# Storing a layer's output also as columns, so that the next layer need not turn it

### What is the reference?

```python
def sage_conv(x, src, dst, W_l, b_l, W_r, n_nodes):
    agg = segment_sum(x[src], dst)
    cnt = segment_sum(ones, dst)
    return (agg / maximum(cnt, 1)[:, None]) @ W_l.T + b_l + x @ W_r.T

h = relu(sage_conv(x, ...));  x1 = layernorm(x + sage_conv(h, ...))

# attention on x1
ex = exp(alpha - amax[dst])                      # one score per edge and head
out = segment_sum((v[src] + e) * ex / denom[dst], dst)
x_r = x1 @ Wskip + bskip
beta = sigmoid(concat([out, x_r, out - x_r]) @ Wbeta)
h = x1 + beta * x_r + (1 - beta) * out           # then a norm over the nodes, an FFN, a residual
```

### What was edited?

sage2_phase turns each finished tile of x1 (xo) back to columns with four transposes into a PSUM bank, ScalarE copies that bank to SBUF (xoT), and SP stores it to a new scratch x1T, beside the store of rows. The turning of tile t comes at the end of TensorE's step t + 5. The bank is the one that the overflow rows used alone before. attn_phase loads its tile of x1 straight from x1T into xT, now a ring of five, and its transposes and ScalarE copy of x1 are gone; the freed bank gives the other transposed tile (pO) two banks. Two of the four message windows of a tile are now issued by ScalarE, between its copy and its sigmoid.

```diff
@@ -744,7 +744,7 @@
...
     NT = TILES
-    WR, XR, HR, OHR, YR = 4, 4, 4, 3, 3
+    WR, XR, HR, OHR, YR = 4, 4, 4, 3, 4
     ctx = ExitStack()
...
@@ -773,7 +773,7 @@
...
         pR = [ps("prow_" + "abc"[q], [P, NB, D]) for q in range(3)]
-        pover = ps("pover", [P, D])
+        pX = ps("pxo", [P, TILE])

...
@@ -783,7 +783,10 @@
...
         rstd_made, shift_ready, out_ready = sem("rstd_made"), sem("shift_ready"), sem("out_ready")
-        over = Overflow(nc, C, "sage2", sb, sem, pover[:, :], D, C.big[0:B3, :], B2, 0, 2)
+        over = Overflow(nc, C, "sage2", sb, sem, pX[:, 0:D], D, C.big[0:B3, :], B2, 0, 2)
+        xoT = sb("xoT", [P, 3, TILE])
+        back_ps, xoT_ready = sem("back_ps"), sem("xoT_ready")
+        xoT_out = [sem(f"xoT_out{k}") for k in range(3)]
         block = ctx.enter_context(nc.Block())
...
@@ -801,14 +804,22 @@
...

+            def store_features(t):
+                sp.wait_ge(xoT_ready, t + 1)
+                sp.dma_start(C.x1T[:, t * TILE:(t + 1) * TILE], xoT[:, t % 3, :]).then_inc(xoT_out[t % 3], 16)
+
             nodes(0)
...
             over.sync(sp)
-            for t in range(2, NT + 6):
+            for t in range(2, NT + 8):
                 if t < NT:
                     nodes(t)
-                if t >= 6:
+                if 6 <= t < NT + 6:
                     store(t - 6)
+                if t >= 8:
+                    store_features(t - 8)
+            for k in range(3):
+                sp.wait_ge(xoT_out[k], 16 * ((NT - 1 - k) // 3 + 1))
             for k in range(YR):
...
@@ -849,14 +860,26 @@
...

+            def back(t):
+                pe.wait_ge(out_ready, t + 1)
+                if t:
+                    pe.wait_ge(xoT_ready, t)
+                else:
+                    pe.wait_ge(over.done, 1)
+                for b in range(NB):
+                    mm = T.transpose(pX[:, b * P:(b + 1) * P], xo[:, t % YR, b, :], C.ident[:, :])
+                mm.then_inc(back_ps, 1)
+
             sums(0)
-            for t in range(NT + 1):
+            for t in range(NT + 5):
                 if t + 1 < NT:
...
                     product(t)
-                if t >= 1:
+                if 1 <= t <= NT:
                     turn(t - 1)
+                if t >= 5:
+                    back(t - 5)

...
@@ -881,16 +904,25 @@
...
                     act.wait_ge(out_in[k], 16 * (t // YR))
+                    act.wait_ge(back_ps, t - YR + 1)
                 for b in range(NB):
...

+            def read_back(t):
+                act.wait_ge(back_ps, t + 1)
+                if t >= 3:
+                    act.wait_ge(xoT_out[t % 3], 16 * (t // 3))
+                S.activation(xoT[:, t % 3, :], pX[:, :], ACT.Copy).then_inc(xoT_ready, 1)
+
             read(0)
-            for t in range(NT + 3):
+            for t in range(NT + 6):
+                if t >= 6:
+                    read_back(t - 6)
                 if t + 1 < NT:
                     read(t + 1)
-                if t >= 3:
+                if 3 <= t < NT + 3:
                     apply(t - 3)
...
@@ -1333,7 +1365,7 @@
...
     AW = D + HEADS + 1
-    WR, XR, HR, OHR, TR = 4, 3, 4, 4, 3
+    WR, XR, HR, OHR, TR = 4, 5, 4, 4, 3
     ctx = ExitStack()
...
@@ -1347,51 +1379,55 @@
...
         win = sb("win", [P, WR, NB, AW])
-        xin = sb("xin", [P, XR, NB, D])
         oh = sb("oh", [P, OHR, NB, P])
...
         outT = sb("outT", [P, TR, TILE])
-        xT = sb("xT", [P, TR, TILE])
+        xT = sb("xT", [P, XR, TILE])
         sumT = sb("sumT", [P, TR, TILE])
...
         pagg = [ps("pagg_" + "ab"[q], [P, NB, 2 * P]) for q in range(2)]
-        pO, pX, pS, pG = ps("pout", [P, TILE]), ps("px", [P, TILE]), ps("pskip", [P, TILE]), ps("pgate", [P, TILE])
+        pO = [ps("pout_" + "ab"[q], [P, TILE]) for q in range(2)]
+        pS, pG = ps("pskip", [P, TILE]), ps("pgate", [P, TILE])

...
         den_made, rden_made, outr_ready, deg_made = sem("den_made"), sem("rden_made"), sem("outr_ready"), sem("deg_made")
-        out_ps, x_ps, skip_ps, gate_ps = sem("out_ps"), sem("x_ps"), sem("skip_ps"), sem("gate_ps")
-        outT_ready, xT_ready, sum_ready = sem("outT_ready"), sem("xT_ready"), sem("sum_ready")
+        out_ps, skip_ps, gate_ps = sem("out_ps"), sem("skip_ps"), sem("gate_ps")
+        outT_ready, sum_ready = sem("outT_ready"), sem("sum_ready")
         beta_ready, dif_ready, gain_ready, h_ready = sem("beta_ready"), sem("dif_ready"), sem("gain_ready"), sem("h_ready")
...

+        def load_messages(eng, t, first, last):
+            k = t % WR
+            starts = nc.values_load_multi_w_load_instructions(
+                C.ptr[0:1, NB * t + first:NB * t + last], engines=(eng.engine,), min_val=0, max_val=EROWS + P * (OV - 1))[1]
+            for b in range(first, last):
+                eng.dma_start(win[:, k, b, :], C.msga[ds(starts[b - first], P), :]).then_inc(win_in[k], 16)
+
         @block.sync
...
             def windows(t):
-                k = t % WR
                 if t >= WR:
                     sp.wait_ge(agg_done, t - WR + 1)
-                starts = nc.values_load_multi_w_load_instructions(
-                    C.ptr[0:1, NB * t:NB * (t + 1)], engines=(sp.engine,), min_val=0, max_val=EROWS + P * (OV - 1))[1]
-                for b in range(NB):
-                    sp.dma_start(win[:, k, b, :], C.msga[ds(starts[b], P), :]).then_inc(win_in[k], 16)
+                load_messages(sp, t, 0, NB // 2)

...
                 if t >= XR:
-                    sp.wait_ge(x_ps, t - XR + 1)
-                sp.dma_start(xin[:, k, :, :], rows_tile(C.x1, t)).then_inc(x_in[k], 16)
+                    sp.wait_ge(gate_ps, t - XR + 1)
+                    sp.wait_ge(sum_ready, t - XR + 1)
+                sp.dma_start(xT[:, k, :], C.x1T[:, t * TILE:(t + 1) * TILE]).then_inc(x_in[k], 16)

...
@@ -1411,10 +1447,10 @@
...
                 pool.wait_ge(outT_ready, t + 1)
-                pool.wait_ge(xT_ready, t + 1)
+                pool.wait_ge(x_in[t % XR], 16 * (t // XR + 1))
                 if t >= 1:
                     pool.wait_ge(h_ready, t)
-                nc.gpsimd.tensor_tensor(sumT[:, q, :], outT[:, q, :], xT[:, q, :], ALU.add).then_inc(sum_ready, 1)
+                nc.gpsimd.tensor_tensor(sumT[:, q, :], outT[:, q, :], xT[:, t % XR, :], ALU.add).then_inc(sum_ready, 1)

...
@@ -1435,29 +1471,23 @@
...
             def turn(t):
+                pe.wait_ge(outr_ready, t + 1)
+                if t >= 2:
+                    pe.wait_ge(outT_ready, t - 1)
+                for b in range(NB):
+                    mm = T.transpose(pO[t % 2][:, b * P:(b + 1) * P], outr[:, t % 2, b, :], C.ident[:, :])
+                mm.then_inc(out_ps, 1)
+
+            def products(t):
+                q = t % TR
                 pe.wait_ge(x_in[t % XR], 16 * (t // XR + 1))
                 if t:
-                    pe.wait_ge(xT_ready, t)
-                for b in range(NB):
-                    mm = T.transpose(pX[:, b * P:(b + 1) * P], xin[:, t % XR, b, :], C.ident[:, :])
-                mm.then_inc(x_ps, 1)
-                pe.wait_ge(outr_ready, t + 1)
-                if t:
-                    pe.wait_ge(outT_ready, t)
-                for b in range(NB):
-                    mm = T.transpose(pO[:, b * P:(b + 1) * P], outr[:, t % 2, b, :], C.ident[:, :])
-                mm.then_inc(out_ps, 1)
-
-            def products(t):
-                q = t % TR
-                pe.wait_ge(xT_ready, t + 1)
-                if t:
                     pe.wait_ge(dif_ready, t)
-                T.matmul(pS[:, :], C.wsk[:, :], xT[:, q, :], start=True, stop=True).then_inc(skip_ps, 1)
+                T.matmul(pS[:, :], C.wsk[:, :], xT[:, t % XR, :], start=True, stop=True).then_inc(skip_ps, 1)
                 pe.wait_ge(outT_ready, t + 1)
...
                     pe.wait_ge(beta_ready, t)
-                T.matmul(pG[:, :], C.gw[:, 1, :], xT[:, q, :], start=True, stop=False)
+                T.matmul(pG[:, :], C.gw[:, 1, :], xT[:, t % XR, :], start=True, stop=False)
                 T.matmul(pG[:, :], C.gw[:, 0, :], outT[:, q, :], start=False, stop=True).then_inc(gate_ps, 1)
...
@@ -1476,20 +1506,23 @@
...
                 q = t % TR
-                act.wait_ge(x_ps, t + 1)
+                act.wait_ge(out_ps, t + 1)
                 if t >= TR:
...
                     act.wait_ge(gate_ps, t - TR + 1)
-                S.activation(xT[:, q, :], pX[:, :], ACT.Copy).then_inc(xT_ready, 1)
-                act.wait_ge(out_ps, t + 1)
-                if t >= TR:
                     act.wait_ge(dif_ready, t - TR + 1)
-                S.activation(outT[:, q, :], pO[:, :], ACT.Copy).then_inc(outT_ready, 1)
-
+                S.activation(outT[:, q, :], pO[t % 2][:, :], ACT.Copy).then_inc(outT_ready, 1)
+
+            act.wait_ge(over.done, 1)
+            for t in range(WR):
+                load_messages(act, t, NB // 2, NB)
             read(0)
...
                     read(t + 1)
+                if t + WR < NT:
```

(21 more changed lines are left out.)

### What did one profiled run look like?

How to read it: one execution, slowest core, us unless ns; L and a number is a source line. 1 busy time by engine, 2 the same in 40 slices (tenths; PEclk the granted TensorE clock), 3 DMA queues, 4 the chain that set the end, 5 groups by cost and what they waited for, 6 DMA issues and landing times. The chain is left out here.

```text
span 5222.0 us, 69477 instructions
## 1 busy us (share of the span) xinstructions
PE 4151.1 (79%) x18116; PEld 2796.4 (54%) x18116; DVE 2979.5 (57%) x10134; ACT 2067.6 (40%) x5016; POOL 2975.4 (57%) x3075
## 2 busy tenths in 40 slices
PE   2566767767998499989999799998898856666777
PEld 2344444444555366644444377776788833435665
DVE  4333357761222799955555433332677779985676
ACT  0122234441111233345555455554222257773444
POOL 0677677767775133322222365553777667766776
PEclk9788889896777799999999899999999977766666
DMA  9677767762221566644444355554899967765555
GB/s 320 161 210 209 219 180 212 209 188 56 55 55 44 188 171 172 176 125 145 143 144 145 117 159 163 163 163 136 271 308 310 290 181 209 210 189 136 157 159 146
DMA packets 1146046, 913.22 MB, mean 175 GB/s; under 512 B 147201, under 2 KB 1005212, under 8 KB 1145657
## 3 DMA queue, kind: packets, MB, share of 16 engines
q1 hardware_dynamic: 1012745, 663.81, 42.9%
q0 software_dynamic: 94288, 206.16, 14.6%
q10 hardware_dynamic: 38624, 38.82, 2.4%
HBM read 572.26 MB, written 361.84 MB: 179 GB/s over the span
## 5 line engine op out<-in xcount | busy, mean ns | idle before, releaser
L1229 POOL DMA_INDIRECT ga_win<-scratch_big,c_idx x392 | 372.3, 950 | 246.5 <-issue 96.4
L1229 POOL DMA_INDIRECT gb_win<-scratch_big,c_idx x392 | 382.1, 975 | 128.3 <-issue 119.6
L621 POOL DMA_INDIRECT sa_win<-scratch_big,c_idx x392 | 372.4, 950 | 127.1 <-issue 115.9
L1229 POOL DMA_INDIRECT gc_win<-scratch_big,c_idx x392 | 372.2, 950 | 125.9 <-issue 117.1
L1229 POOL DMA_INDIRECT sb_win<-scratch_big,c_idx x392 | 371.9, 949 | 125.9 <-issue 117.0
L1229 POOL DMA_INDIRECT po_win<-scratch_big,c_idx x392 | 371.7, 948 | 125.2 <-issue 113.3
L2592 POOL TENSOR_TENSOR ff_small<-ff_small,ff_half_pow 128x4 f32<-128x4 f32 x98 | 98.8, 1008 | 540.1 <-DVE ff_small L2560 540.1
L1417 POOL TENSOR_TENSOR at_sumT<-at_outT,at_xT 128x512 f32<-128x512 f32 x98 | 151.8, 1549 | 408.5 <-DVE at_hT L1549 304.9
L1675 PE MATMUL ga_prow<-c_wg,ga_h1T 128*128 128x256 f32 x1568 | 354.6, 379 | 1.8 <-ACT ga_outb L1716 1.8
L1675 PEld LDWEIGHTS ga_prow<-c_wg,ga_h1T 128*128 128x128 f32 x1568 | 297.8, 190 | 84.3 <-issue 48.8
L1716 ACT ACTIVATE ga_outb<-ga_prow,c_dinv 128x256 f32<-128x256 f32 x392 | 153.8, 475 | 271.7 <-PE ga_prow L1675 271.7
(11 more groups left out here) (563 smaller groups left out, 11197.6 us busy)
## 6 DMA issues: line engine op xcount, KB each, us to landing
scratch_big<-ga_outb SPq DMA_DIRECT2D x98, 512.0 KB, 3.5
gb_rin<-scratch_big SPq DMA_DIRECT2D x98, 512.0 KB, 5.7
at_win<-scratch_msga SPq DMA_DIRECT2D x392, 68.5 KB, 1.9
scratch_big<-in_x ACTq DMA_DIRECT2D x1, 25088.0 KB, 91.5
sa_xT<-in_xT SPq DMA_DIRECT2D x98, 256.0 KB, 3.3
scratch_sT<-sa_hT SPq DMA_DIRECT2D x98, 256.0 KB, 3.6
scratch_big<-sa_hrow SPq DMA_DIRECT2D x98, 256.0 KB
sb_hT<-scratch_sT SPq DMA_DIRECT2D x98, 256.0 KB, 3.9
```

Of the source, the lines that this page charges most:

```text
L621: pool.indirect_dma_start(out=win[:, k, b, :], out_offset=None, in_=C.big[0:B2, :], in_offset=bass.IndirectOffsetOnAxis(ap=C.idx[:, 0, at: ...
L1229: pool.indirect_dma_start(out=win[:, k, b, :], out_offset=None, in_=table, in_offset=bass.IndirectOffsetOnAxis(ap=idx[:, at:at + 1], axis= ...
```

### How long did it take before?

| | |
|---|---|
| time, median of 3 runs | 5220.11 us (5214.17 to 5224.04) |
| profiled execution: its own time, span | 5223.83 us, 5222.0 us |
| whole span, busy | PE 4151.1 (79%), DVE 2979.5 (57%), ACT 2067.6 (40%), POOL 2975.4 (57%) |
| first to last sb_xo write (second convolution) | 695.0 to 1173.7 us |
| first to last at_hT write (attention) | 1779.2 to 2229.4 us |
| 750 to 1150 us (second convolution), busy us | PE 290.78, DVE 286.67, ACT 174.82, POOL 302.76; PE clock 0.92, DMA share 0.72, 211 GB/s |
| 1790 to 2220 us (attention), busy us | PE 412.44, DVE 400.11, ACT 162.59, POOL 142.44; PE clock 1.00, DMA share 0.61, 173 GB/s |
| 392 gathers of sb_win, busy + idle before | 371.9 + 125.9 us |
| 392 gathers of gb_win (second graph convolution) | 382.1 + 128.3 us |

### What was predicted before the run?

In attention late windows from SP's queue hold up nearly gapless VectorE; in the second convolution GpSimd sets the pace. 5220 - 24 (attention) + 4 (tail) + 3 (gathers) = 5203 us, range 5190 to 5224.

### What happened to the run time?

New time over old: 0.9949, so faster.

The kernel after takes 5196.76 us (median of 4, 5189.84 to 5199.14) against 5221.73 us before (median of 4, 5214.17 to 5224.04). The ratio is 0.9949, 95% interval 0.9937 to 0.9961: faster by half a per cent, 25 us.

The account below looks back on a forecast made before the run.

Parts of the forecast that it names:

- SP's queue, which needs about 4.4 us a tile and sometimes more, delays the windows: Attention: TensorE waits for message windows issued by SP, so VectorE idles 0.26 us a tile ahead of at_den.
- the dropped transposes earn nothing of their own: Attention: TensorE gets slack, but a tile falls only from 4.65 to about 4.40 us, not by the transposes' time.
- -24 us for attention: Attention: a tile falls from 4.65 to about 4.40 us, over 98 tiles, for -24 us.
- +4 us for a longer tail of the second convolution: End of the second convolution: five more turns and a last store add 4 us.
- +3 us for gathers slowed by denser transfers: Second convolution: DMA share rising from 0.72 may slow the gathers a little, +3 us.
- the 85% forecast: Second convolution: TensorE goes from 73% to about 85% with the added transposes, beside GpSimd, which sets the pace.
- The rival: Attention: ScalarE's issues delay the sigmoid, 24 us unearned; gathers slow 13 us; with tail 5237 us; chance of slower 0.10.

### Why was the prediction right, and which sizes were off?

The main cause of the measured 25 us is the issue time of the SP queue in attention. That queue sent out four message windows, a tile of x1 and a store for each tile of nodes. A clean round took 4.46 us: 1.89 for the windows, 0.43 and 0.50 for the other two, and some 1.6 us in which the addresses for the windows are read. About one round in four held a late group of windows (2.2 to 3.2 us in place of 1.89), a few held another late issue, and the mean round was 4.72 us. One clean and one late round stand here, by the starts of the windows 4.46 and 6.03 us long (timeline of SP's queue, before):

```profile
1802.49 1.89 SPq L1388 DMA_DIRECT2D at_win<-scratch_msga  x4
...
1806.95 3.13 SPq L1388 DMA_DIRECT2D at_win<-scratch_msga  x4
...
1812.98 1.98 SPq L1388 DMA_DIRECT2D at_win<-scratch_msga  x4
```

VectorE needs 4.39 us a tile, and TensorE with all its work keeps that pace. So SP was the slowest of all, though no list of busy engines shows it. What gives it away is that it never waited (its stores went out at least 7.3 us after their data were ready), that TensorE began a tile's sums as soon as the last window had landed (median 0.09 us after), and that SP's mean round equals the mean interval between tiles, 4.72 and 4.70 us. With two windows moved to ScalarE the tiles come every 4.39 us.

Two runs show the cause from both sides. With the split alone put into the kernel before, the time was 5189.17 us against 5217.84 (0.9944), and with only the 0.5 us store moved from SP to ScalarE and all windows left where they were, 5200.03 against 5230.2 (0.9939). With the columns but all windows on SP it was 5216.29 against 5217.84 (0.9999, 0.999 to 1.0009): what the change is named after earns nothing in the whole time that can be measured. By itself it made attention 9 us shorter (450.2 to 441.3 us) and the second convolution 2.9 us longer.

- The prediction said that SP's queue, which needs about 4.4 us a tile and sometimes more, delays the windows, and that VectorE, gapless otherwise, is the bound behind it. Right. On "DMA: Bandwidth & Descriptors" (the section "Issuing engines are not separate DMA queues") the Trainium skill says that starting DMAs on several engines "will only save the time on the sequencer it takes to initiate the DMA, which is usually small relative to the DMA itself". The first half agrees with the traces: a window's landing did not get quicker with the split (median 1.9 us before; 2.6 on SP and 3.2 on ScalarE after), and only issuing time was saved. The second half is no guide here: one issue (0.33 us) is small beside one window's landing, but the 1.89 us for four are as long as it, and with the rest of the round they were the limit.
- It said that the dropped transposes earn nothing of their own. Right: with four transposes a tile put back into the changed kernel, TensorE was busy 390.00 of 390 us and the time was 5196.41 us, the changed kernel's 5196.76.
- It took -24 us for attention, from VectorE's idle time ahead of one instruction (23.6 us in 430, 0.26 us a tile). This term was mis-sized: attention became 32.0 us shorter, 29.1 of it between the first and the last tile result and 3.0 between the first window's load and the first result (a stretch that took 16.8 to 21.3 us over all kernels measured here). The idle time itself was read rightly: VectorE's idle time fell from 0.33 to 0.07 us a tile, by the 0.26 us. What the sum left out is that a stall also makes VectorE's busy time longer, 4.38 us a tile before and 4.32 after. Its instructions overlap by a little when nothing is awaited, and a wait takes that away. In the trace of before, at_den starts 0.65 us after at_dif where the sums are ready, though at_dif takes 0.73 us; where they are late, the idle time counts only from the end of at_dif:

```profile
1995.62 0.73 DVE L1534 SCALAR_TENSOR_TENSOR at_dif<-at_pskip,c_bskc,at_outT 128x512 f32<-128x512 f32 x1
1996.27 0.18 DVE L1516 TENSOR_SCALAR at_den<-at_pagg_a 128x32 f32<-128x32 f32 x1
...
2000.01 0.73 DVE L1534 SCALAR_TENSOR_TENSOR at_dif<-at_pskip,c_bskc,at_outT 128x512 f32<-128x512 f32 x1
2001.93 0.19 DVE L1516 TENSOR_SCALAR at_den<-at_pagg_b 128x32 f32<-128x32 f32 x1 [1.19 <-PE at_pagg_b L1434]
```

The interval of the results, start to start, holds both parts: in the trace of before it was 4.70 us in the mean and 4.39 where nothing was late, and 0.31 us times the 90 intervals averaged is 28 us.
- It took +4 us for a longer tail of the second convolution and +3 us for gathers slowed by denser transfers. The stage cost 3.1 us in the profile (3.3 us with the column store alone put into the kernel before). Its end alone grew by 4.0 us, from the last xo write to the next phase 8.97 us in place of 4.97, and the gathers were not slowed: mean 948 ns as before, with the DMA share up from 0.72 to 0.87. The +3 did not come. TensorE's share of the stage went to 78%, not to the 85% forecast, which changed nothing, since GpSimd set the pace.
- The rival, that ScalarE's own window issues delay the sigmoid and the kernel takes 5237 us, did not come true. In the changed kernel ScalarE still waited for TensorE's gate product before its sigmoid, 213.4 us in 390, about 2.4 us a tile, so the issues fell into time in which it had nothing else to do. In one round it copied to SBUF until 1994.15 us, issued two windows from 1994.67 to 1995.55 and began the sigmoid at 1996.56.

The sum came to -17 us and the measurement to -25: the two errors, 8 us too little in attention and some 4 too much in the second convolution, point the same way, and 5 us more in unchanged code ahead of both hid a part of them in the profiled execution. That the total came out only 6 us from the forecast (5203 and 5196.76) is in that part luck.

What stays open: why some issues are late. A late group of windows took 0.3 to 1.3 us longer than the rest on SP's queue, mostly in one issue of 1 to 1.7 us in place of 0.33. Late groups occur on SP's queue in every kernel measured here, and on ScalarE's where it issues windows; no run separates their cause.

### What carries over to other kernels?

A queue that issues transfers is an engine with a budget of its own. Add up its issues and address reads per tile and hold the sum against the busiest engine's; if it never waits and its consumer starts as soon as each transfer lands, it is the bottleneck, and moving one issue to an engine with slack, here even a store of half a microsecond, may be all that is needed. A change that saves engine work and moves issues at the same time should be taken apart, since here the large part of it (a scratch tensor, stores of 26 MB, four transposes a tile moved) was the part that earned nothing measurable in the whole time. To size a stall, take the start-to-start interval of one result per tile and subtract the clean interval; the idle time before one instruction leaves out the overlap that is lost with each stall.

### What was not expected of the hardware?

TensorE and VectorE, both recorded as nearly always busy, did not lose pace to each other: with only the windows split, TensorE was busy 390.00 of 390 us (by modelled ends) and VectorE 383.80, both at 4.39 us a tile, and every tile came on time. A stall of VectorE cost more than its idle time: tiles that came late before had 4.41 us of VectorE's busy time, the others 4.33. And 256 KB more of stores per tile, at a DMA share of 0.87 and 263 GB/s, left the gathers that GpSimd issues at 948 ns, as they were at 0.72.
